# Score stacks of two parts on opposite row halves, and a new order of the work around the maxima

## What was changed

- q and k are cut into two parts each (f32r, the 32-bit format of TensorE's fast product) instead of three bf16 ones. A head has 3 pairs of parts, 48 rows, and with the mask row and the rows for the maximum 64. Even heads are on partitions 0 to 63, odd heads on 64 to 127. The stacks are zeroed first, and their first-sequence DMAs go by block of 8 heads.
- A maximum product and a score product of opposite halves are issued in turn (`side_by_side`); LAG is 17 instead of 15. The maxima of the first 16 turns use four banks instead of two.
- Top parts are copies in f32r straight from the loaded rows, not a bit mask on VectorE and then a copy on ScalarE; a projection starts with top times top. The top part of Wq is made by VectorE, that of Wk by ScalarE.
- For sequence 1, the own keys (`ks`) are made in quarters behind maxima 8 to 11, and their product with q on GpSimd. Self scores of sequence 0 come behind maximum 3, of sequence 1 behind score 1. Warm-up products between the projections are gone.
- The chain from maxima to the rows of the stack has 4 operations for each block of heads instead of 6. The softmax of the blend weights and the far products of the averages are prepared at other places.

```diff
+HALF = P // 2
+PARTS = ((0, 0), (0, 1), (1, 0))
+STEP = len(PARTS) + 1
+MASK_ROW, TOP_ROW = STEP - 1, 2 * STEP - 1
+NPARTS = 2
+QUADS = H // NB // 2
+TOPS = 2 * NPARTS * QUADS
...
+LAG = 17
 THREE = range(21)
-TOP_PADS = 9
+FOUR = range(LAG - 1)
 TX = T + 2
-WARM = 14
+WARM = 12
...
+        four = [m_bank[0], s_bank[1], s_bank[0], m_bank[1]]
+        uses += [(f"m{n % H}", n // H, four[n % 4] if n in FOUR else m_bank[n % 2], (max_ready, n // H, n % H + 1))
+                 for n in range(B * H)]
...
-        def slot(h):
-            return h % 8 * NB + h // 8
+        def half_of(h):
+            return HALF * (h % 2)
+
+        def place(h):
+
+            return h % 8 // 2, h // 8
...
+        def stack_part(eng, b, e, part, stack, n, ready, done, side):
+
+            wait(eng, ready, b, e + 1)
+            for at, pairs in enumerate(PARTS):
+                if pairs[side] == n:
+                    eng.dma_start(stack[b][at:P:STEP, :, e, :].bitcast(F32), part[b][n][:, e, :].bitcast(F32))\
+                        .then_inc(done[e][b], 16)
...
+            for e in range(NB):
+                for n in range(NPARTS):
+                    q_into_stack(sp_eng, 0, e, n)
+                for n in range(NPARTS):
+                    k_into_stack(sp_eng, 0, e, n)
...
+            def by_parts(name, done, b, weights, rows, order, each_block):
+
+                n = TX if b == 0 else T
+                for es in ((0, 1),) if b == 0 else ((0,), (1,)):
+                    for i, (w, r, needs) in enumerate(order):
+                        for need in needs:
+                            pe.wait_ge(need, 1)
+                        for e in es:
+                            if b == 0:
+                                dst = (bank_of[f"{name}{e}", b] if i else bank(f"{name}{e}", b))[:, 0:TX]
+                            else:
+                                dst = (bank_of[name, b] if i or e else bank(name, b))[:, T * e:T * e + T]
+                            for k in range(NB):
+                                last = mm(dst, weights[w][:, k, blk(e)], rows[r][:, k, 0:n], start=(i == 0 and k == 0),
+                                          stop=(i == len(order) - 1 and k == NB - 1))
+                            if i == len(order) - 1 and (each_block or e == NB - 1):
+                                last.then_inc(done.sem, 1)
...
             def max_scores(b, h):
 
+                if h == 0 or h == 8 and b == 0:
+                    pe.wait_ge(q_stacked[h // 8][b], 16 * len(PARTS))
+                    pe.wait_ge(k_stacked[h // 8][b], 16 * len(PARTS))
                 if h == 0:
-                    pe.wait_ge(q_stacked[b], 16 * len(PARTS))
-
-                    pe.wait_ge(k_stacked[b], 16 * (len(PARTS) if b else len(PARTS) - NPARTS))
-                    pe.wait_ge(k_high_stacked, 16 * NPARTS)
                     pe.wait_ge(mask_stacked[b], 16)
-                    pe.wait_ge(stack_consts[b], 32)
+                    pe.wait_ge(const_stacked[b], 32)
                 dst = bank(f"m{h}", b)
-                rows = slice(0, MASK_ROW + 1)
-                for t in range(NB):
-                    last = mm(dst[:, T * t:T * t + T], q_stack[b][rows, slot(h), blk(t)], k_stack[b][rows, slot(h), :],
+                rows = slice(half_of(h), half_of(h) + HALF)
+                q, e = place(h)
+
+                def one(t):
+                    return mm(dst[:, T * t:T * t + T], q_stack[b][rows, q, e, blk(t)], k_stack[b][rows, q, e, :],
                               start=True, stop=True)
-                last.then_inc(pe_max.sem, 1)
+                return one, pe_max.sem
...
+            def side_by_side(*products):
+
+                for n in range(NB):
+                    for one, done in products:
+                        last = one(n)
+                        if n == NB - 1:
+                            last.then_inc(done, 1)
...
-            pe.wait_ge(x2_cut[0], 1)
-            for _ in range(3):
+            pe.wait_ge(x2_in[0], 16)
+            for _ in range(2):
                 keep_warm(o_bank[1])
-            pe.wait_ge(wq_copied, 1)
-            pe.wait_ge(wq_rested, 1)
             q_of(0)
-            pe.wait_ge(wk_copied, 1)
-            pe.wait_ge(wk_rested, 1)
             k_of(0)
             ks_of(0)
-            for _ in range(2):
-                keep_warm(m_bank[1])
             q_of(1)
-            for _ in range(2):
-                keep_warm(m_bank[1])
             k_of(1)
-            pe.wait_ge(loaded_ident, 48)
-            self_of(0)
-            ks_of(1)
+            pe.wait_ge(loaded_ident, 32)
 
             def quarters(first, product_of, b):
-                return {first + NB * n + k: (product_of, b, (n,), (k,)) for n in range(NB) for k in range(NB)}
-
-            after_max = {**quarters(0, vs_of, 0), **quarters(4, vp_of, 0), **quarters(8, vs_of, 1),
-                         **quarters(12, vp_of, 1)}
-            after_score = {12: [lambda: top_rows(1, 0)],
-                           20: [lambda: top_rows(1, 1)], 21: [blend_rows], 22: [lambda: sums_natural(0)],
-                           25: [lambda: attended(0)], 27: [lambda: attention_out(0)],
-                           29: [lambda: hidden(0)]}
-            for n in range(B * H + LAG):
-                if n >= LAG:
-                    s = n - LAG
-                    if s == 4:
-                        top_rows(0, 1)
-                    scores(s // H, s % H)
-                if n < B * H:
-                    max_scores(n // H, n % H)
-                    if n == 10:
-                        top_rows(0, 0)
-                    if n == 0:
-                        pe.wait_ge(wv_copied, 1)
-                        pe.wait_ge(wv_rested, 1)
-                    if n in after_max:
-                        product_of, b, ns, ks = after_max[n]
-                        product_of(b, ns, ks)
-                    if n == 7:
-                        self_of(1)
-                if n >= LAG:
-                    if s >= 5 and s % 4 == 1:
-                        values((s // 4 - 1) // 4, (s // 4 - 1) % 4)
-                    for stage in after_score.get(s, ()):
-                        stage()
+                return {first + NB * n + k: (lambda n=n, k=k: product_of(b, (n,), (k,))) for n in range(NB)
+                        for k in range(NB)}
+
+            after_max = {**quarters(0, vs_of, 0), **quarters(4, vp_of, 0),
+                         **{8 + NB * e + half: (lambda e=e, half=half: ks1_quarter(e, half)) for e in range(NB)
+                            for half in range(2)},
+                         **quarters(12, vs_of, 1), **quarters(16, vp_of, 1)}
+            ahead_of_score = {1: lambda: top_rows(0, 1), 9: lambda: top_rows(1, 0), 17: lambda: top_rows(1, 1)}
+            after_score = {1: [lambda: self_of(1)], 21: [lambda: sums_natural(0)], 22: [blend_rows],
+                           24: [lambda: attended(0)], 26: [lambda: attention_out(0)],
+                           28: [lambda: hidden(0)]}
+            for n in range(0, LAG - 1, 2):
+                side_by_side(max_scores(0, n), max_scores(0, n + 1))
+                if n == 0:
+                    pe.wait_ge(wv_copied, 1)
+                    pe.wait_ge(wv_rested, 1)
+                after_max[n]()
+                after_max[n + 1]()
+                if n == 2:
+                    self_of(0)
+                if n == 10:
+                    top_rows(0, 0)
+            side_by_side(max_scores((LAG - 1) // H, (LAG - 1) % H))
+            after_max[LAG - 1]()
+            for s in range(B * H):
+                n = s + LAG
+                if s in ahead_of_score:
+                    ahead_of_score[s]()
+                if n < B * H and s % 8 == 0:
+                    side_by_side(max_scores(n // H, n % H))
+                    side_by_side(scores(s // H, s % H))
+                elif n < B * H:
+                    side_by_side(max_scores(n // H, n % H), scores(s // H, s % H))
+                else:
+                    side_by_side(scores(s // H, s % H))
+                if n in after_max:
+                    after_max[n]()
+                if s >= 5 and s % 4 in (1, 2):
+                    values((s // 4 - 1) // 4, (s // 4 - 1) % 4, (s % 4 - 1,))
+                for stage in after_score.get(s, ()):
+                    stage()
             input_gate(0, (0,))
...
-            def cut_copy(dst, bits, after, done):
-                act.wait_ge(after, 1)
-                fn(dst, bits, ACT.Copy).then_inc(done, 1)
+            def top_part(dst, whole, landed, done):
+                act.wait_ge(landed, 16)
+                fn(dst, whole, ACT.Copy).then_inc(done, 1)
...
+            def tops(b, e):
 
                 hs = slice(H // 2 * e, H // 2 * e + H // 2)
-                n = 6 * e
-                if stage == 0:
-                    wait(dve, max_ready, b, H // 2 * e + H // 2)
-                    wait(dve, self_score_ready, b, 1)
```

(74 more changed lines are left out.)

486 lines of the change are left out of this document (227 added, 259 removed).

## What the kernel has to compute

```python
def _L0_cond_ref(seq1, seq2, seq_len1, Wq, bq, Wk, bk, Wv, bv, Wo, bo, b_prev, b_self):   # 16 heads of 16
    query = seq2 + b_self
    key = jnp.concatenate([seq1 + b_prev, seq2 + b_self], 1)
    value = jnp.concatenate([seq1, seq2], 1)
    q, k, v = (heads(y @ W + b) for y, W, b in ((query, Wq, bq), (key, Wk, bk), (value, Wv, bv)))
    score_prev = jnp.einsum('bhqd,bhkd->bhqk', q, k[:, :, :l1]) * SCALE
    score_self = (q * k[:, :, l1:]).sum(-1, keepdims=True) * SCALE
    score_prev = jnp.where(mask, score_prev, -jnp.inf)
    weights = softmax(jnp.concatenate([score_prev, score_self], -1))
    attn = einsum(weights[..., :-1], v[:, :, :l1]) + weights[..., -1:] * v[:, :, l1:]
    return attn @ Wo + bo
def _L1_cond_ref(x, ...):          # four exponential averages, 256 channels
    ctx = causal_ema(x, tau_ctx)
    gated = x * sigmoid(concat([x, ctx]) @ Wg.T + bg)
    mod = 0.5 + sigmoid(gelu(x @ Wn1.T + bn1) @ Wn2.T + bn2)
    traces = causal_ema(gated * mod[..., None], tau)
    temporal = einsum('dbtc,dc->btc', traces, softmax(blend, axis=0))
    out = (gelu(x @ Wsoma.T + bsoma) * sigmoid(temporal @ Wtemp.T + btemp)) @ Wout.T
    return layernorm(out) * gamma + beta
x = x + _L0_cond_ref(...)
x = x + _L1_cond_ref(...)
```

## The kernel as it stood

| | |
|---|---|
| measured, median of 3 runs | 108.4 us |
| profiled execution, its time | 109.44 us |
| span of that execution, slowest core (core 4) | 107.6 us |
| spans of the 8 cores | 106.1 to 107.6 us |
| busy: PE, PEld, DVE, ACT, POOL | 94.9, 72.4, 77.8, 51.9, 46.4 us |
| share of the chain that ended last: PE, DVE, issue, DMA, POOL | 48, 23, 9, 7, 6% |
| chain: two pairs of warm-up products, at 16.77 and 18.64 us | 0.45 us each pair |
| chain: six maxima back to back, from 23.58 us | 3.68 us |
| chain: last operation of the last chain of maxima starts | 49.63 us |
| PE and DVE busy in 45 to 50 us | 4.57 and 3.99 us |
| PE and DVE busy in 65 to 70 us | 5.00 and 2.65 us |
| PE and DVE busy in 100 to 107.6 us | 2.47 and 4.96 us |

### Its profile

How to read it: one execution, slowest core, us unless ns; L and a number is a source line. 1 busy time by engine, 2 the same in 40 slices (tenths; PEclk the granted TensorE clock), 3 DMA queues, 4 the chain that set the end, 5 groups by cost and what they waited for, 6 DMA issues and landing times.

```text
span 107.6 us, 1931 instructions; the slowest of 8 cores (106.1 to 107.6 us)
## 1 busy us (share of the span) xinstructions
PE 94.9 (88%) x667; PEld 72.4 (67%) x667; DVE 77.8 (72%) x184; ACT 51.9 (48%) x108; POOL 46.4 (43%) x69
## 2 busy tenths in 40 slices
PE   4968499999999799998999999999999999999900
PEld 1315498898878454553656659978888978898700
DVE  2474869689999969965495991838993386827991
ACT  4955484994124867977766629381031302031200
POOL 5878715449700030002399900072658728440220
PEclk9999859999999999999999999999999999999995
DMA  0897488997770830000000000000000000000022
GB/s 12 173 247 245 126 174 249 261 187 229 212 208 29 289 112 3 0 5 0 11 0 0 3 6 0 0 0 0 0 0 0 0 9 0 0 0 0 0 97 97
DMA packets 7188, 8.03 MB, mean 75 GB/s; under 512 B 1554, under 2 KB 5413, under 8 KB 7179
## 3 DMA queue, kind: packets, MB, share of 16 engines
q1 hardware_dynamic: 6800, 7.45, 25.5%
q0 software_dynamic: 352, 0.45, 1.4%
q10 hardware_dynamic: 27, 0.01, 0.0%
HBM read 4.11 MB, written 0.52 MB: 43 GB/s over the span
## 4 chain that ended last, share of the span: by engine, by line
PE 48%; DVE 23%; issue 9%; DMA 7%; POOL 6%; SPq 2%; ACT 1%; POOLq 1%; DVEq 0%
DVE row_max L1016 12%; DMA xt<-in_xt 7%; PE o_bank L516 6%; PE s_bank L399 5%; PE o_bank L399 4%; POOL qk_room L1399 4%; PE m_bank L483 4%; PE x_bank L390 3%; PE m_bank L567 3%; PE o_bank L390 3%; PE s_bank L503 3%; DVE qf L1075 2%; PE o_bank L539 2%; PE x_bank L539 2%; PE s_bank L610 2%
## 5 line engine op out<-in xcount | busy, mean ns | idle before, releaser
L1016 DVE TENSOR_REDUCE row_max<-m_bank 128x2 f32<-128x512 f32 x32 | 20.1, 683 | 2.3 <-PE m_bank L483 2.2
L798 ACT ACTIVATE probs<-s_bank 128x512 f32<-128x512 f32 x25 | 14.4, 596 | 6.3 <-PE s_bank L503 6.1
L483 PE MATMUL m_bank<-k_stack,q_stack 97*128 97x256 bf16 x64 | 12.4, 276 | 1.0 <-DVE row_max L1016 0.5
L503 PE MATMUL s_bank<-q_stack,k_stack 100*128 100x256 bf16 x50 | 9.0, 274 | 0.4 <-DMA q_stack<-top_t 0.2
L1399 POOL TENSOR_TENSOR qk_room<-qk_room 128x448 f32<-128x448 f32 (+2 forms) x6 | 5.4, 904 | 7.4 <-DVE qk_room L1118 7.2
L516 PE MATMUL o_bank<-probs,v_ones 128*32 128x256 f32 x128 | 8.6, 385 | 0.0
L428 PE MATMUL o_bank<-warm 128*128 128x512 bf16 x17 | 6.2, 533 | 2.4 <-DVE warm L1182 1.4
L1390 POOL TENSOR_TENSOR state_in<-far_in,mod_n 128x512 f32<-128x512 f32 (+1 forms) x4 | 4.1, 1056 | 9.0 <-DVE mod_n L1089 9.0
L483 PEld LDWEIGHTS m_bank<-k_stack,q_stack 97*128 97x128 bf16 x64 | 4.5, 99 | 4.0 <-DVE row_max L1016 3.0
L1399 POOL TENSOR_TENSOR qk_room<-qk_room,v_self 128x384 f32<-128x384 f32 (+3 forms) x8 | 5.8, 721 | 2.3 <-DVE v_self L1118 1.4
L1380 POOL TENSOR_TENSOR self_pv<-v_self,self_p 128x512 f32<-128x512 f32 x2 | 2.5, 1240 | 9.7 <-issue 9.7
(11 more groups left out here) (286 smaller groups left out, 279.4 us busy)
## 6 DMA issues: line engine op xcount, KB each, us to landing
q_stack<-qk_room SPq DMA_DIRECT2D x12, 128.0 KB, 3.2
k_stack<-qk_room SPq DMA_DIRECT2D x9, 128.0 KB, 2.4
x2t<-in_x2t SPq DMA_DIRECT2D x2, 258.0 KB, 6.5
xt<-in_xt SPq DMA_DIRECT2D x2, 258.0 KB, 8.2
wg<-in_wg SPq DMA_DIRECT2D x1, 512.0 KB
out<-result SPq DMA_DIRECT2D x4, 128.0 KB, 1.8
k_stack<-qk_room POOLq DMA_DIRECT2D x3, 128.0 KB, 2.7
soma_room<-in_wq SPq DMA_DIRECT2D x1, 256.0 KB, 4.3
```

What stands on the lines that cost most here:

```text
L483: last = mm(dst[:, T * t:T * t + T], q_stack[b][rows, slot(h), blk(t)], k_stack[b][rows, slot(h), :], start=True, stop=True)
L503: last = mm(dst[:, T * k:T * k + T], k_stack[b][rows, slot(h), blk(k)], q_stack[b][rows, slot(h), :], start=True, stop=True)
L798: fn(probs[:, h % 8, :, :], halves(bank_of[f"a{h}", b]), ACT.Exp, scale=SCALE).then_inc(probs_ready.sem, 1)
L1016: v.reduce_max(row_max[b][:, :, h], halves(bank_of[f"m{h}", b]), AX.X).then_inc(max_ready.sem, 1)
```

## Forecast, written ahead of the run

Keys' input, then TensorE, bound the kernel up to the first maximum, VectorE the maxima, TensorE the work behind. 108.4 less 5.5 (maxima ending sooner) plus 1.1 (more scores after) gave 104.0 us, range 101.8 to 106.8.

## On the chip

Run time went up by 2.8%.

The changed kernel takes 111.46 us (median of 4 runs; three of them 111.36 to 111.53) against 108.46 (4 runs) on the same chip: ratio 1.028, 95% interval 1.025 to 1.030, 3.0 us slower where 4.4 us faster was forecast. One of the four, 121.6 us with a core at a clock of 0.86, is left out of the ratio as disturbed.

The account below looks back on a forecast made before the run.

Parts of the forecast that it names:

- The early start: Ahead of the first maximum: copied top parts, moved products and dropped warm-up products bring it 3.6 us sooner, from 23.31.
- The self products: Ahead of the first maximum: they move behind it, taking 1.03 us with their wait out of the front part.
- first maximum near 19.7: End of the front part: the first maximum starts near 19.7 us instead of 23.31, 3.6 us sooner.
- maxima end at 44.1: End of the maxima: 24.4 us after the first maximum, at 44.1 us against 49.6, 5.5 us sooner.
- a maximum and a score on opposite halves run together: Stretch of the maxima: opposite row halves let two products run together, so that VectorE should set the pace.
- so VectorE should set the pace: 17 at 0.63, 15 at 0.70: Stretch of the 32 maxima: VectorE paces; with four shorter top chains of about 0.8 they make 24.4 us, against 26.
- About 1.1 goes back: Behind the maxima: 17 scores instead of 15 follow, at ScalarE's 0.6 each, returning about 1.1 of the 5.5 us.
- Moved work: Own keys of sequence 1 (1.52 us) and self products (1.03 with wait) move behind the first maximum, counted as gain.
- The strongest way to a slower kernel: Stack rows land 5 us late ahead of head 0 or 16, halves don't overlap, slots cost 0.9: 110 us; slower 0.07.

Follow-up runs that it names:

- the old order: The changed kernel with its score loop in the order of the kernel before (15 heads of lag, whole value products): 119.21 us with half rows, 110.9 with all rows.
- Twins of the two orders over all rows: The changed kernel, and the same with the kernel before's loop order, both with maximum and score products over all 128 rows: 110.17 and 110.9 us.

## Review

### Why the prediction was wrong

The forecast was 104.0 us, 4.4 us faster, range 101.8 to 106.8; measured were 111.46.

The main cause of the outcome: TensorE sets the pace of the score loop, the stretch from the first maximum to the last score. The early start was in part bought by moving work into this loop, where it is paid again, and the half-row products on opposite halves, which were to make the loop shorter, did not. On cores at full clock the loop took 44.5 us instead of 38.4, which ate the whole early start of 4.4 to 4.7 us and more. By the traces, 2.3 of these 6.1 us are the work moved in, 1.7 are more waits of TensorE, and 2.1 are changes of product shape less what the overlap saved. Each change between 64-row products and products of full width or of 32 columns costs TensorE 0.14 us in bf16 (a maximum and its quarter of a projection took 0.86 us instead of 0.59 when only the rows of the kernel before were cut to 64) and about 0.2 in f32r, and the loop has 63 changes of shape where it had 14. With the products over all 128 rows, 28 changes and no overlap, the loop still took 44.0 us and the kernel 110.17: the overlap and the changes that come with it about cancel.

Point by point:

- The early start was forecast as 3.6 us and was 4.4 to 4.7 us on cores at full clock. The stacks landed in time. How much each part gave (copies instead of masks, top times top first, the work moved behind, the warm-up products dropped) no run separates. The self products were read as 1.03 us "with their wait"; 1.03 is the products alone, and a wait of 0.24 us stands ahead of them.
- The times of before that the forecast started from are of one core, on which TensorE was at 1.2 GHz for 3.4 us ahead of the first maximum and which stood 1.6 us behind the others there. The gains are differences on that core and don't suffer from it, but the times at which things were to start do: on a core at full clock "first maximum near 19.7" means 18.1, where 16.9 to 17.6 came, and "maxima end at 44.1" means 42.5.
- That a maximum and a score on opposite halves run together was right: with all products put on one half, so that nothing overlapped, the loop took 48.7 us instead of 44.5.
- The step that failed is "so VectorE should set the pace: 17 at 0.63, 15 at 0.70". It priced two pairs of products as if they stood alone. Two heads with two quarters of a projection took 1.33 us of TensorE, 0.66 a head, where the old turn was 0.59. A lone score product behind the maxima took 0.43 us with its edges, where before it took 0.22 to 0.39. The stretch of the maxima, forecast to shrink from 26.3 to 24.4 us, took 27.7 (16.88 to 44.55). That it ended near the forecast 44.1 was luck: the start was earlier than forecast, and the 44.1 was of a core 1.6 us late. VectorE was idle 4.9 us in front of the maxima, where before it was 2.4.
- "About 1.1 goes back" behind the maxima was far too small. From the last maximum product to the last score product it took 18.3 us against 14.0 (59.95 less 45.92 before, 61.37 less 43.12 after), 4.2 us more: two more scores, value products in two pieces with two edges each, and 1.1 us more waits.
- Moved work was booked as gain and not booked again where it went: own keys of sequence 1 and self scores, 2.3 us, now lie in the loop that TensorE paces. This is the plainest mistake: TensorE work that moves from ahead of a TensorE-bound stretch into it gives nothing. The 2.3 us are these 20 products at their measured times; no run put them back.
- Waits in the loop grew from 1.64 to 3.39 us.
- The clock wasn't in the sum at all. Three cores of eight ran 3.4 us at 1.2 GHz, which cost them about 1 us each; the slowest ended 1.3 us above the median of the cores at full clock, against 0.4 before. The same order with the score products over all 128 rows had no such stretch in its profiled execution and took 110.17 us. That half rows in f32r bring such falls is supported by two comparisons, this one and the old order (119.2 us with half rows, seven of eight cores fallen, against 110.9 with all rows, one fallen). With all half rows put on one half, so without overlap, six of eight cores fell and the kernel took 134 us. It is not shown as a cause. Why 64 rows in bf16 in the kernel before kept the clock up on all cores stays open: that kernel differs in number format, in order and in waits, and no run separates them.
- The order of the loop (a score 17 heads behind its maximum, split value products) cost the loop 1.7 us at full clock. Put back, it moved the end of a core by only 0.5 us, as TensorE then waited 0.66 us for VectorE right behind the loop.
- The strongest way to a slower kernel was drawn half right: it had the slower turn, but from halves that don't overlap and late stacks. Neither happened, and that its 110 us lies near the 111.46 measured is chance.

Not settled is how much a change of shape costs in the exact place of each of the 63; 0.14 and 0.2 us are from single turns, in bf16 the mean over the loop was 0.10, and 8 us for the 49 more (4.2 us of overlap and 1.8 us fewer waits in the kernel with one half, plus the 2.1) is a balance, not a measurement.

### What to carry to other kernels

Half-row products on opposite halves save TensorE time where many of them follow each other (eight in 0.67 us, though here the kernel took no less for it, as VectorE was waited for); strewn singly between full products each little run buys two shape changes, about 0.3 to 0.4 us in all, for 0.24 us of overlap. Before counting a shorter way to the first product of a stretch as gain, ask whether TensorE paces the stretch and add to it all that was moved in. And look at every core's granted clock, not the mean, before you take times from a core: here the slowest core before and the slowest after both had a stretch at 1.2 GHz.

### What the runs showed of the hardware

- Two 64-row f32r products of 256 columns on opposite halves start at the same moment and step by 0.12 us as one full product does. On one half they follow each other, 0.12 us apiece.
- A change between 64 rows and full products costs 0.27 us in and out in bf16. Around a run of 64-row f32r products four steps of 0.20 to 0.23 us stand where 0.12 is usual.
- Waits alone did not decide the clock. Behind a wait of 0.5 us TensorE fell from 2.4 to 1.2 GHz on three cores of the changed kernel and not on the five others, which had the same wait; the kernel before had one of 0.55 us on all eight cores and the changed kernel over all rows waits of 0.5 to 1.1 us on five, with no fall. With half rows in the old order seven cores fell around waits of 0.66 to 1.75 us and stayed down 10 to 24 us, one of them with TensorE at 8.6 of 9 us busy, and the eighth, with a wait of 0.21 us there, kept its clock; with all half rows on one half two cores fell with no wait above 0.12 us in the 10 us before. Twins of the two orders over all rows had one such fall in the profiled executions, of 3 us on one core, or none. The Trainium skill, "TensorE: Matmul & The Clock Gate", section "Part 1: The HAM clock gate (the "warmup" mystery)", says that a monitor sets the clock by how busy TensorE has been. In the profile's own count of busy time this trace doesn't bear it out: with half rows in the old order, core 0 stood at 1.2 GHz with 8.6 of 9 us busy, core 5 at 2.4 GHz with 7.6. At the lower clock the same products are counted busy for longer, though: 51 products on core 0 and 91 on core 5.
